# A table of half-tiles for all work beside the scans of a Mamba layer with an FP4 FFN

### What does this kernel compute?

```python
def attn(x):                                   # Mamba block
    x_main, z = split(x @ in_proj_w.T + in_proj_b, 2)
    xc = silu(causal_conv(x_main, conv_w, taps=4) + conv_b)
    ssm = xc @ x_proj_w.T + x_proj_b           # B: 16, C: 16, delta: 1
    delta = softplus(ssm[..., -1:])
    for t in range(SEQ):                       # for every channel and state
        h = exp(-exp(A_log) * delta[t]) * h + delta[t] * B[t] * xc[t]
        y[t] = sum(h * C[t]) + D * xc[t]
    r = (y * silu(z)) @ out_proj_w.T + out_proj_b + x
    return layernorm(r) * ln_gamma + ln_beta
def ffn(x):                                    # fq: FP4 round trip in blocks of 16
    h = silu(fq(x) @ fq(w_gate).T) * (fq(x) @ fq(w_up).T)
    return fq(h) @ fq(w_down).T
x = layernorm(x + attn(x))
x = layernorm(x + ffn(x))
```

### What does the change do?

The numbers of the half-tiles are taken from four tables, one for each engine, and most are new. Bias, residual, softplus, the two row products of x_proj (`rows`), and each of the four down products get places of their own. The logarithm of the softplus becomes a function of its own (`log_ssm`). The tiles at which the states are summed are written as a formula (`sum_slot`) with the same places as before. The diff, cut to its core; the places left out here are replaced by table entries in the same way.

```diff
+        TE_AT = dict(x1qT=0, down=(0, 0, 1, 1), gate_up=(2, 3, 5, 7), bias=10, residual=10, turn=6, rows=(7, 8),
+                     ssm=10, out_proj=(12, 12), x_tok=(13, 16), xT=17, conv0=(18, 19, 19, 19), conv1=(21, 23, 23, 23),
+                     z=(27, 29), hqT=(28, 29), down_res=30, sums_from=11, sums_lag=5)
+        AC_AT = dict(x1qT=1, gate_up=(3, 4, 7, 9), y=(3, 5), out=7, rows=10, silu_z=13, silu_gate=10, ssm=13, ln=13,
+                     x_tok=(14, 16), xT=16, conv=19, step_h=19, x1=25, order_dt=25, silu_conv=26, z=(28, 30),
+                     step_x1=27, hqT=(28, 30), by_token=(1, 9, 15, 25), save=(13, 20, 25))
+        VE_AT = dict(stats_out=0, mom_out=2, skip=8, gate=9, stats_r=12, mom_r=13, amax_h=(11, 17), centre=14,
+                     sum_s=15, stats_s=16, inv_h=18, mom_s=17, scaled_h=(19, 19), add_h=(21, 22), round_h=(23, 25),
+                     amax_x1=23, scaled_x1=26, add_x1=27, round_x1=28)
+        GP_AT = dict(select=(0, 3, 9, 13), out=0, xb=2, hidden=(4, 5), rstd_r=6, scale_h=8, softplus=7, rstd_s=10,
+                     scale_x1=12, back_h=(12, 12), back_x1=14)
+
+        def sum_slot(h):
+
+            return max(TE_AT["sums_from"] + h // 2, h + TE_AT["sums_lag"])
...
                 for k in range(N):
-                    if g is not None and k in (1, 4, 9):
-                        select_B(g, (1, 4, 9).index(k) + 1)
-                    if e3 is not None and k == 2:
+                    if g is not None and k in GP_AT["select"][0:3]:
+                        select_B(g, GP_AT["select"].index(k) + 1)
+                    if e3 is not None and k == GP_AT["out"]:
                         rsqrt(e3, 2)
-                    if e is not None and k == 3:
+                    if e is not None and k == GP_AT["xb"]:
                         x_plus_beta(e)
...
+            def log_ssm(f):
                 act.wait_ge(sp_chain, 3 * f + 3)
                 A.activation(sp_log[:, :], sp_exp[:, :], ACT.Ln, bias=1.0).then_inc(sp_ready, 1)
...
-                    k, m = u // 2, u % 2
-                    ahead = tile_at(s, k + DA_AHEAD)
+                    ahead = tile_at(s, u // 2 + DA_AHEAD)
                     if ahead is not None:
-                        exp_dA(ahead, m)
-                    if g is not None and u % (2 * GROUP) in (1, 2, 3, 4):
-                        dbx_by_token(g, u // (2 * GROUP), u % (2 * GROUP) - 1)
-                    if e2 is not None and u == 1:
+                        exp_dA(ahead, u % 2)
+                    for q in range(GROUPS):
+                        if g is not None and 0 <= u - AC_AT["by_token"][q] < CH:
+                            dbx_by_token(g, q, u - AC_AT["by_token"][q])
+                    if e2 is not None and u == AC_AT["x1qT"]:
                         drain_x1qT(e2)
...
-                    if f is not None and u == (11 if s == 1 else 9):
+                    if f is not None and u == (11 if s == 1 else AC_AT["rows"]):
                         drain_rows(f)
-                    if s > 1 and u == 10 and (f is not None or e2 is not None):
+                    if f is not None and u == (13 if s == 1 else AC_AT["ssm"]):
+                        drain_ssm(f)
+                    if s > 1 and u == AC_AT["silu_z"]:
                         if s == 2:
                             silu_z(1)
                         if f is not None:
                             silu_z(f)
-                        if e2 is not None:
-                            silu_gate(e2)
-                    if f is not None and u == (13 if s == 1 else 11):
-                        drain_ssm(f)
+                    if e2 is not None and u == AC_AT["silu_gate"]:
+                        silu_gate(e2)
+                    if f is not None and u == (13 if s == 1 else AC_AT["ln"]):
+                        log_ssm(f)
...
-            def down(e2, i):
-                pe.wait_ge(hqT_ready, CH * e2 + 2 * i + 2)
-                for c in (2 * i, 2 * i + 1):
-                    for j in range(FC):
-                        w = P if j < FC - 1 else FREM
-                        last = T.matmul(f_ps[:, c * P:(c + 1) * P], hqT[0:w, c, j * P:(j + 1) * P],
-                                        down_wT[0:w, j, :], start=False, stop=(j == FC - 1), skip_group_check=True)
-                if i == 1:
+            def down(e2, c):
+                pe.wait_ge(hqT_ready, CH * e2 + c + 1)
+                for j in range(FC):
+                    w = P if j < FC - 1 else FREM
+                    last = T.matmul(f_ps[:, c * P:(c + 1) * P], hqT[0:w, c, j * P:(j + 1) * P],
+                                    down_wT[0:w, j, :], start=False, stop=(j == FC - 1), skip_group_check=True)
+                if c == CH - 1:
                     last.then_inc(down_filled, 1)
...
-                    before, odd = (N * (s - 1) + (u - 5) // 2, (u - 5) % 2)
-                    if u < 5 and 0 <= before < TILES:
-                        sum_states(before, odd)
-                    if e2 is not None and u == 0:
+                    for h in range(2 * N):
+                        if g is not None and sum_slot(h) == u:
+                            sum_states(N * g + h // 2, h % 2)
+                        if g is not None and g > 0 and sum_slot(h) == u + SLOTS:
+                            sum_states(N * (g - 1) + h // 2, h % 2)
+                    if e2 is not None and u == TE_AT["x1qT"]:
                         x1q_transposed(e2)
-                    if e3 is not None and u in (0, 1):
-                        down(e3, u)
+                    for c in range(CH):
+                        if e3 is not None and u == TE_AT["down"][c]:
+                            down(e3, c)
...
```

More of the change, by code:

```diff
@@ L562, in _ @@
                 for k in range(N):
-                    if g is not None and k in (1, 4, 9):
-                        select_B(g, (1, 4, 9).index(k) + 1)
-                    if e3 is not None and k == 2:
+                    if g is not None and k in GP_AT["select"][0:3]:
+                        select_B(g, GP_AT["select"].index(k) + 1)
+                    if e3 is not None and k == GP_AT["out"]:
                         rsqrt(e3, 2)
-                    if e is not None and k == 3:
+                    if e is not None and k == GP_AT["xb"]:
                         x_plus_beta(e)
-                    if e2 is not None and k in (5, 6):
-                        silu_times_up(e2, k - 5)
-                    if e is not None and k == 7:
+                    for i in range(2):
+                        if e2 is not None and k == GP_AT["hidden"][i]:
+                            silu_times_up(e2, i)
+                    if e is not None and k == GP_AT["rstd_r"]:
                         rsqrt(e, 0)
-                    if e2 is not None and k == 8:
+                    if e2 is not None and k == GP_AT["scale_h"]:
                         scale_of_h(e2)
-                    if f is not None and k == 8:
+                    if f is not None and k == GP_AT["softplus"]:
                         softplus(f)
-                    if e is not None and k == 10:
+                    if e is not None and k == GP_AT["rstd_s"]:
                         rsqrt(e, 1)
-                    if e is not None and k == 12:
+                    if e is not None and k == GP_AT["scale_x1"]:
                         scale_of_x1(e)
-                    if e2 is not None and k in (12, 13):
-                        scale_back_h(e2, k - 12)
-                    if f is not None and k == 14:
+                    for i in range(2):
+                        if e2 is not None and k == GP_AT["back_h"][i]:
+                            scale_back_h(e2, i)
+                    if f is not None and k == GP_AT["select"][3]:
                         select_B(f, 0)
-                    if e is not None and k == 15:
+                    if e is not None and k == GP_AT["back_x1"]:
                         scale_back_x1(e)
@@ L814, in _ @@
                         drain_z(1, u - 13)
[L815 to L819, removed]
+                    if e2 is not None and u in AC_AT["gate_up"]:
+                        drain_gate_up(e2, AC_AT["gate_up"].index(u))
+                    for b in range(2):
+                        if e is not None and u == AC_AT["y"][b]:
+                            drain_y(e, b)
+                    if e3 is not None and u == AC_AT["out"]:
                         normalise_out(e3)
-                    if f is not None and u == (11 if s == 1 else 9):
+                    if f is not None and u == (11 if s == 1 else AC_AT["rows"]):
                         drain_rows(f)
-                    if s > 1 and u == 10 and (f is not None or e2 is not None):
+                    if f is not None and u == (13 if s == 1 else AC_AT["ssm"]):
+                        drain_ssm(f)
+                    if s > 1 and u == AC_AT["silu_z"]:
                         if s == 2:
@@ L834, in _ @@
                         drain_x_tok(1, 1)
```

(140 more changed lines are left out.)

15 lines of the change are left out of this document (7 added, 8 removed).

### What did one profiled run look like?

One profiled execution on the slowest core, in us unless ns is written; L12 is line 12 of the kernel. 1 busy time (PEld: TensorE's weight loads), 2 busy tenths in 40 slices (PEclk: granted clock), 3 DMA queues, 4 the chain that ended last, 5 costly groups with the idle time before them and its releaser, 6 DMA issues.

```text
span 640.1 us, 10511 instructions
## 1 busy us (share of the span) xinstructions
PE 569.0 (89%) x3888; PEld 464.5 (73%) x3888; DVE 478.9 (75%) x719; ACT 437.9 (68%) x780; POOL 474.5 (74%) x362
## 2 busy tenths in 40 slices
PE   6899998999989999899989999999987898788164
PEld 3468786877687888779687887879786788676143
DVE  3499879677669967896759867896769858993823
ACT  2587776967696959686786959686795658444242
POOL 1266978787879977888778977888788977995433
PEclk9899999999999999899989999899989999999697
DMA  3501312231123112131113113131203112000000
GB/s 95 214 18 70 99 67 75 93 84 66 67 85 100 67 67 101 29 138 67 62 41 100 66 67 102 34 116 67 83 19 83 67 67 100 0 2 18 0 16 17
DMA packets 21857, 43.63 MB, mean 68 GB/s; under 512 B 2882, under 2 KB 16686, under 8 KB 17710
## 3 DMA queue, kind: packets, MB, share of 16 engines
q1 hardware_dynamic: 21806, 42.96, 20.2%
HBM read 40.58 MB, written 2.37 MB: 67 GB/s over the span
## 4 chain that ended last, share of the span: by engine, by line
PE 64%; ACT 12%; DVE 10%; POOL 6%; issue 6%; DMA 1%; SPq 0%; DVEq 0%; POOLq 0%; ACTq 0%
PE dbx_ps L1403 19%; PE y_ps L1422 12%; PE f_ps L1317 8%; PE gr_ps L1472 4%; DVE hs L1028 4%; PE dbx_ps L1401 4%; POOL hc L501 3%; PE f_ps L1502 3%; ACT L713 2%; ACT dA L713 2%; PE f_ps L1363 2%; ACT L687 1%; PE gr_ps L1440 1%; PE f_ps L1352 1%; ACT L666 1%
## 5 line engine op out<-in xcount | busy, mean ns | idle before, releaser
L501 POOL TENSOR_TENSOR hc<-hs,C_rep 128x1024 f32<-128x1024 f32 x128 | 303.9, 2375 | 91.2 <-DVE hs L1028 54.5
L1403 PEld LDWEIGHTS dbx_ps<-sel_B,x_tok 128*128 128x128 f32 x1536 | 190.9, 192 | 57.4 <-issue 28.8
L1403 PE MATMUL dbx_ps<-sel_B,x_tok 128*128 128x128 f32 x1536 | 208.3, 279 | 14.0 <-DVE hs L1028 13.4
L1028 DVE TENSOR_TENSOR_SCAN hs<-dA,h_last,dbx_ps 128x512 f32<-128x512 f32 x128 | 161.9, 1272 | 54.2 <-PE dbx_ps L1403 38.0
L1028 DVE TENSOR_TENSOR_SCAN hs<-dA,dbx_ps 128x512 f32<-128x512 f32 x128 | 154.3, 1213 | 53.4 <-PE dbx_ps L1403 37.1
L713 ACT ACTIVATE dA<-dt_rep,A_neg 128x512 f32<-128x512 f32 x256 | 177.1, 716 | 17.6 <-DVE hs L1028 13.6
L1422 PE MATMUL y_ps<-ident,hc 128*128 128x128 f32 x1024 | 149.3, 277 | 0.1
L1422 PEld LDWEIGHTS y_ps<-ident,hc 128*128 128x128 f32 x1024 | 121.9, 144 | 1.2 <-issue 0.7
L725 ACT ACTIVATE dbx_tok<-x_tok,Bdt_tok 128x256 f32<-128x256 f32 x128 | 63.4, 497 | 0.0
L1317 PE MATMUL f_ps<-xT,conv_wT 128*128 128x512 f32 x112 | 57.5, 600 | 0.0
L1401 PE MATMUL dbx_ps<-ident,dbx_tok 128*128 128x128 f32 x256 | 40.6, 283 | 15.3 <-ACT dbx_tok L725 12.4
(11 more groups left out here) (241 smaller groups left out, 773.8 us busy)
## 6 DMA issues: line engine op xcount, KB each, us to landing
C_rep<-C_dram SPq DMA_DIRECT2D x32, 1024.0 KB, 4.8
x_front<-in_L_attn_x_dram SPq DMA_DIRECT2D x8, 256.0 KB, 2.8
x_epi<-in_L_attn_x_dram SPq DMA_DIRECT2D x8, 256.0 KB, 2.8
dt_raw<-dt_dram SPq DMA_DIRECT2D x7, 256.0 KB, 5.6
out_dram<-out_sb SPq DMA_DIRECT2D x7, 256.0 KB, 2.3
hs<-in_L_attn_in_proj_w_dram SPq DMA_DIRECT2D x1, 256.0 KB, 2.7
C_dram<-ssm_rows SPq DMA_DIRECT2D x8, 32.0 KB, 3.9
out_dram<-out_sb SPq DMA_DIRECT2D x2, 128.0 KB, 1.8
```

What stands on the lines that cost most here:

```text
L501: G.tensor_tensor(hc[:, j % HC_RING, :, :], hs[:, j % H_RING, :].rearrange("p (m t) -> p m t", m=BLKS), C_rep[:, at:at + 1, :].broadcast_t ...
L1028: V.tensor_tensor_scan(h, dA[:, j % DA_RING, m, :], dbx_ps[:, m, :], first, ALU.mult, ALU.add)\
L1403: last = T.matmul(dbx_ps[:, m, c * P:(c + 1) * P], x_tok[:, g % 2, c, m * P:(m + 1) * P], sel_B[:, j // GROUP % SEL_RING, n % GROUP * CH + ...
```

### What were the times without the change?

| | |
|---|---|
| median of 3 runs | 642.32 us (642.25 to 643.14) |
| the profiled execution | 641.83 us, its span 640.1 us |
| TensorE matmul busy | 569.0 us (89%) |
| VectorE busy | 478.9 us (75%) |
| GpSimd busy | 474.5 us (74%) |
| ScalarE busy | 437.9 us (68%) |
| chain that ended last | PE 64%, ACT 12%, DVE 10%, POOL 6%, issue 6% |

### Did it help?

The kernel now needs 4.3% less time.

The changed kernel takes 614.68 us (613.41 to 615.9), against 642.29 us of the kernel before in the same runs: a ratio of 0.9572, with a 95% interval of 0.9543 to 0.9602. That is 27.6 us less, where 11 us were forecast. The profiled execution took 613.77 us, its span 612.0 us.

What follows compares the result with a forecast made beforehand. The prediction took TensorE to set the pace in the middle stages, so only its waits or standstills between scans could be won. Sum: 642.3 - 12.4 - 2 + 3 = 631 us, between 619 and 642.

Steps and rivals of the forecast that it cites:

- The first term: Middle stages: TensorE's six waits for ScalarE's dbx_tok row products, about 2.1 us each, should go, winning 12.4 us.
- the second: All other moves: 2 us gained in the last two stages, 3 us given back because nearly full TensorE finds other waits.
- The wait that the forecast named: TensorE waiting for dbx_tok, ScalarE's row products, stage after stage: 12.4 us in 6 times, about 2.1 us each.
- The step that credited the gain to ScalarE's table switches: ScalarE's z silu, softplus and logarithm at half-tile 13, behind the fourth row product: product ready about 5 us earlier, winning 12.4 us.
- A table load cost what was said: On ScalarE, a second switch to silu adds one 1.28 us load a stage; with 15 us free in 70, off the path.
- The term for the other moves: Down halves and convolution bunched, hidden product in GpSimd's gap, statistics beside TensorE's bursts: 2 us gained, 3 us given back.
- The 3 us given back by new waits: On TensorE: being nearly full, it finds other waits, costing 3 us in the sum.
- The way to the slower side: Later softplus and x1, bunched convolution: VectorE and TensorE wait 3 us a stage in five stages, 15 us, giving 645; slower 0.14.

### Why was the prediction wrong?

The forecast was 631 us, with a range from 619 to 642 us; 614.68 us were measured. The direction was right, the size and the part of the change it came from were not. The forecast's sum had two terms: 12.4 us won by ending TensorE's wait for the row products dbx_tok, and all other moves at 2 us won and 3 us given back, a loss of 1 us. Measured, ending that wait and the half clock behind it won 15.9 us, by another part of the change than the one forecast, and the other moves won 11.2 us. The first term was 3.5 us too small, the second 12.2 us off; these 15.7 us are nearly all of the 16.3 us between 631 and 614.68 us.

- **The main cause is two TensorE operations, the bias and the residual, in new places.** Moved alone from half-tiles 3 and 5 to 10, they took the kernel from 641.79 to 625.85 us, 15.9 of the 27.6 us; put back alone in the changed kernel they cost 13.9 us (628.59 us). The forecast left them out of the sum, without a reason. In the kernel before they stood ahead of the product of x_proj (the one that fills ssm_rows), after which ScalarE's long burst begins, so they pushed the burst back; now they lie behind it, and TensorE has 2 us of work in hand while ScalarE is at its burst. With them moved alone, TensorE's waits for dbx_tok fell from 12.4 to 2.6 us, although ScalarE took 12.4 us from ssm_rows (its copy of the product of x_proj) to the fourth row product as before. Put back in the changed kernel, they did not bring the wait back, since TensorE comes to the product 11.2 us after the start of ssm_rows there, and ScalarE in its new order has it ready after 6.8 us; the 13.9 us came by the way told under the new waits below.
- **The wait that the forecast named was the right one, but its price was too low.** It was put at 6 times 2.1 us, 12.4 us. Behind four of the six waits TensorE's granted clock was 0.50 for 3.4 us (the lower of its two levels, 1.2 GHz), and by the estimate that the same work takes twice as long there this is 4 x 3.4 x 0.5 = 6.8 us more (eight matmuls took 1.91 us in such a stretch and 1.06 us outside it). With bias and residual moved alone, wait and half clock together give (12.4 - 2.6) + 6.8 = 16.6 us by this count; in the traces stages 2 to 7 are together 16.9 us shorter, 9.8 us of it standing still and 7.1 us busy time, and the medians of all executions are 15.9 us apart. The forecast had the mean clock of a stage in its rows, 0.98, and put it at nothing. The Trainium skill, "TensorE: Matmul & The Clock Gate", section "Terms", prices time at a lower clock in the same way, as that time times the share of clock that is missing; these traces agree: 6.8 us by that rule, 7.1 us less busy time in stages 2 to 7.
- **The step that credited the gain to ScalarE's table switches, set behind the fourth row product, failed.** In the kernel before the switches did stand ahead of that product, the move makes it ready 5.6 us earlier after ssm_rows, where 5 us were forecast, and it can end the wait. But the time was not won by it: with silu of z, softplus and logarithm put back at half-tiles 10 and 11, the changed kernel takes 614.67 us, the same as without. With the old order put back TensorE, which now has bias and residual to do in between, comes to it 12.0 us after the start of ssm_rows, and ScalarE needs 11.5 us. Made alone in the kernel before, with the switches ahead of the second drain of x_tok, the move ended the wait for dbx_tok and still took 654.63 us, since TensorE then waited 18.2 us for that drain. A release that comes earlier is worth only the wait it ends, and only while nothing else ends that wait too.
- **A table load cost what was said, and one more cost nothing.** Each load takes 1.28 us; the kernel after has one more in a middle stage, and without that load (the old order put back) it is no faster, 614.67 against 614.68 us. The Trainium skill, "ScalarE: Activation LUTs", section "What ACT_TABLE_LOAD costs", gives about 1283 ns for the load, and the trace agrees. It adds a drain of about 1380 ns; here a load starts at 375.89 us and the next activation at 377.19 us, so nothing beyond the load is seen.
- **The term for the other moves, 2 us gained and 3 us given back, was the one most in error; they won about 11 us.** That is the step from bias and residual alone (625.85 us) to the whole change (614.68 us). In the traces 5.5 us of it lie in stages 2 to 7, 4.0 us in stage 8 and 1.2 us in the tail. The new places of VectorE and GpSimd alone win 3.9 us, those of TensorE and ScalarE alone lose 8 us (stages 3 to 6 are each 1.4 to 1.7 us longer); why they lose is not shown. With all four, in the middle stages TensorE has no idle time left (67.52 busy of 67.52 us, where it was 69.34 of 71.73 us with a part at half clock), and stage 8, where VectorE's and GpSimd's places count, fell from 66.8 us before to 61.6 us, counted to the start of its last scan. Which single places of the four tables do it, and what TensorE's new order inside a half-tile adds, stays open.
- **The 3 us given back by new waits did not show.** TensorE's waits for scans fell from 16.3 to 13.0 us. A TensorE that is nearly full was taken as a sign that little could be won. It was full partly with work at half clock, and partly in the wrong half-tiles: with bias and residual early, the changed kernel loses 1.3 us in each of stages 4 to 6, because they then run where TensorE has no wait to fill, and TensorE waits later (0.64 us), where VectorE has the skip and the gate (1.39 and 1.26 us) between its scans; stage 2 loses 2.5 us, with 3.4 us at half clock in it.
- **The way to the slower side, ScalarE's late x1 and the bunched convolution, did not come.** VectorE waits 0.3 us for x_ring in all of stages 5 to 8, and the bunched convolution, part of TensorE's and ScalarE's new places, shows no loss in the whole change; those places lose only beside VectorE's and GpSimd's old ones (633.8 us). The sum given for this way, 645 us, comes out only without the 2 us more that it names; with them it is 643 us.

### What carries over to other kernels?

When engine A waits for engine B, look not only at what B does in that stretch, but at what A does between the operation that starts B's burst and the place where it wants the result: work that nothing waits for yet, moved from ahead of the starter into that interval, ended nearly all of the wait here (12.4 to 2.6 us) without touching B. Price a wait of TensorE with the clock rows behind it, and not by its length alone. Half-tile tables of several engines are one choice: of a set of moves that won 11.2 us together, one half lost 8 us without the other.

### What was not expected of the hardware?

In the kernel before, waits of 2.19 us in the midst of dense work were followed by a granted clock of 0.50 for 3.4 us, in each of stages 4 to 7; a wait of 2.20 us in stage 3 and one of 1.44 us in stage 2 were followed by none. In the changed kernel with bias and residual put back, 3.4 us at 0.50 came in stage 2, where the longest wait ahead of them was 0.89 us. With a wait of 3.65 us for x_tok, eight matmuls of 128 columns took 1.91 us against 1.06 us. So, by an estimate from these rows, the same wait costs 2.2 us or about 3.9 us (2.2 + 3.4 x 0.5), and which of the two is not to be read from its length.
